# Attention and feed-forward layer on one core: normalisation steps of the projection chunks moved later in the order of steps

## The chip, the cores and the metric

The kernel runs on one core of one Trainium2 chip. The metric is the device time of one execution in microseconds, as the median of the runs shown. The profiled execution has a span (first to last instruction) and a time of its own.

## The reference, cut to what matters

The input `x` has 4 batches of 2048 tokens with 256 features, float32. Each batch goes through a strided attention block and a mixture feed-forward block:

```
xn  = layernorm(x) * g + b
qkv = xn @ w_in.T + b_in              # 16 heads of 16
o   = softmax(q k^T / 4, mask) v      # every 8th query sees all keys, the others see only themselves
x1  = x + o @ w_out.T + b_out
x2  = x1 + gelu(layernorm(x1) @ w1.T + b1) @ w2.T + b2     # 1024 hidden features
y   = layernorm(x + x2)
z   = layernorm(y + experts(y))       # top-1 of 8, low-rank part, 1024 hidden features, relu
```

A query that sees only itself gets its own `v` as attention output, so only 256 of 2048 queries of a batch (chunk 0 below) need scores.

## The kernel before

All engines walk through one list `STEPS`, written out by `build_steps`. An engine ignores the steps that have nothing for it and does its part of the others in the order of the list, with semaphores between the engines. So the list fixes the order of each engine's queue, and a step that is moved changes the place of its part on each engine that has one.

The tokens of a batch are cut into 8 chunks of 256 tokens (two tiles of 128), taken in the order `CHUNKS`; the text calls them by place, 0 to 7. A matmul in full precision is three matmuls (`three`: high by high, high by low, low by high part), so each operand exists as a high part (ScalarE) and a low part (VectorE or GpSimd). The steps of a chunk at place q:

- `pa`: VectorE takes the chunk's statistics (L1228, L1231, L1233: two `bn_stats`, two `bn_aggr`, one add); GpSimd turns the variance into 1/sqrt (L869), which waits for VectorE.
- `pb`: VectorE normalises, `xn <- xin` (L1242, two `tensor_scalar` 128x256, from SBUF to SBUF). It waits for L869.
- `pt`: TensorE transposes `xn` (L1482), ScalarE writes the high part `xt..h` (L978), VectorE the low part `xt..l` (L1248).
- `pk`: TensorE multiplies for the keys (12 matmuls 128x256), ScalarE writes the high part `kst` (L990), VectorE the low part (L1255).
- `pv` 0 and 1: TensorE multiplies for the values and the self-attention output, 6 matmuls 128x512 for each tile.
- `xc`: GpSimd adds rows, `x1o <- xin` (L880) and `xin <- xin` (L884), `tensor_tensor` 128x512. L884 waits until `pb` of the same chunk has read `xin`.
- `vx`: ScalarE copies the values to `vals` (L999), VectorE adds the self-attention output to `x1o` (L1265), GpSimd adds `x1o` into `xin` (L891).
- `stk`, `stx`, `ldx`: SyncE issues the stores and loads.

`pt` of the next chunk and `pv` of this one are interleaved: `piece` writes the steps of a place in three parts. In batch 0 the first 17 parts come with no other work between them ("rounds" below: one round is the time from one chunk to the next). After that, and in batches 1 to 3, parts are laid between the items of feed-forward blocks: an item is `up` (6 or 7 matmuls 128x512 and the activation), `dn` (12 matmuls 128x256) and `ev` (ScalarE writes `hid..h`, GpSimd `hid..l`, L927). Two parts go with an item. In batches 1 to 3 item 7 takes four: the last part of place 4, and all three of place 5, with the two transposes `tn` (L1578, TensorE; L1036, ScalarE; L1335, VectorE, `turned..l`) of the next block between them and nothing of the feed-forward. Both `tn` use the same PSUM bank, so the second waits for L1335 of the first. `l2a` and `l2b` (VectorE, L1161 to L1182, `x1in`) prepare that block ahead of its `tn`; GpSimd's 1/sqrt for these is L912, and the final normalisation of a finished expert block is GpSimd's `tensor_scalar` L918.

Of the kernel before, what the change touches and what calls it, by code (L numbers as in the profile page):

```python
# [25 lines left out]
NA = NT // AT  # L26
# [29 lines left out]
CHUNKS = [2, 3, 4, 5, 6, 7, 0, 1]  # L56
# [23 lines left out]
def build_steps():  # L80

    steps = []
    put = steps.append
# [22 lines left out]
    def piece(b, q, part):  # L106
        c = CHUNKS[q]
        if part == 0:
            if q + 1 < NA:
                put(("pb", b, CHUNKS[q + 1]))  # L110
            put(("pk", b, c))
            if q and CHUNKS[q - 1]:
                put(("stx", b, CHUNKS[q - 1]))
            elif q:
                put(("stq", b))
        elif part == 1:
            put(("pv", b, c, 0))
            put(("stk", b, c))
            if q + 2 < NA:
                put(("pa", b, CHUNKS[q + 2]))  # L120
            if c:
                put(("xc", b, c))
        else:
            if q + 1 < NA:
                put(("pt", b, CHUNKS[q + 1]))
            put(("pv", b, c, 1))
            put(("vx", b, c))
            if c == 0:
                put(("pq", b))
            if q and q + XB - 1 < NA:  # L130
                put(("ldx", b, CHUNKS[q + XB - 1]))

# [34 lines left out]
    def projection(b):  # L167
# [4 lines left out]
        if b == 0:  # L172
            k = blocks[0]
            for j in range(17):
                piece(*todo.pop(0))
                for s in {8: [("l2l", k)], 11: [("l2a", k)], 13: [("l2b", k)], 14: [("tn", k, 0)], 15: [("tn", k, 1)]}.get(j, []):
                    put(s)
            share = [2] * 4
        else:
            k = blocks[1]  # L180
            for j, s in enumerate(out_chain(b - 1)):
                extra.setdefault(j, []).extend(s)
            for j, s in {3: [("l2l", k)], 5: [("l2a", k)], 6: [("l2b", k)]}.items():
                extra.setdefault(j, []).extend(s)
            share = [2] * 7 + [4] + [2] * 4
        n = FT * len(blocks)
        ended = None
        for j in range(n):
# [7 lines left out]
            if now:  # L196
                piece(*now.pop(0))
# [5 lines left out]
            if now:  # L203
                piece(*now.pop(0))
# [1440 lines left out]
```

## Time and profile before

| | |
|---|---|
| median of 3 runs | 1577.34 us (1571.21 to 1577.48) |
| profiled execution | 1577.34 us, span 1575.5 us |
| mean granted TensorE clock | 0.971 |
| TensorE busy (matmul) | 1467.2 us, 93% |
| TensorE busy (weight load) | 1082.4 us, 69% |
| VectorE, ScalarE, GpSimd busy | 831.5 us (53%), 729.3 us (46%), 653.6 us (41%) |
| chain that ended last | TensorE 72%, VectorE 10%, GpSimd 4%, ScalarE 4% |

Busy shares are over the whole span; a stage can have another limit than the mean. In the profile PE is TensorE, PEld its weight load, DVE VectorE, ACT ScalarE, POOL GpSimd. `fp32r` is the reduced-precision float in which the parts are held. TensorE's end times are modelled; spans on POOL are rough.

### The profile page before, as it was taken

How to read it: one execution, taken by the hardware profiler on the slowest of the kernel's cores; microseconds unless marked ns; L12 is line 12 of the kernel's file. 1: busy time of each engine (PE TensorE's matmuls, PEld its weight loads, DVE VectorE, ACT ScalarE, POOL GpSimd, SP SyncE). 2: the span in 40 equal slices, each digit the busy share in tenths (PEclk: the TensorE clock that was granted, in tenths of full speed). 3: DMA queues.
4: the chain of work that ended last, by engine and by line, in shares of the span. 5: the costliest groups of instructions: out<-in, count | busy, mean ns of one | idle time of the engine just before them, and what ended most of it. 6: DMA issues, size and time to landing. Idle time of an engine off the chain costs nothing.

```text
span 1575.5 us, 26420 instructions
## 1 busy us (share of the span) xinstructions
PE 1467.2 (93%) x10166; PEld 1082.4 (69%) x10166; DVE 831.5 (53%) x1786; ACT 729.3 (46%) x1071; POOL 653.6 (41%) x536
## 2 busy tenths in 40 slices
PE   4799999999999999999999999999999999999866
PEld 3587755568878666568878765567888865566765
DVE  6655466636555465545655566454746555552320
ACT  3244455553434554454444555454444455455322
POOL 1463321328745313146764422233864431313444
PEclk9999999999999999999999999999999999999978
DMA  7565122205651223103672131311672213210100
GB/s 182 167 190 121 35 60 59 64 19 186 194 122 47 51 52 71 32 32 118 205 165 72 34 73 26 70 41 49 199 205 67 75 37 60 50 24 14 54 14 14
DMA packets 102973, 132.08 MB, mean 84 GB/s; under 512 B 18888, under 2 KB 79248, under 8 KB 99728
## 3 DMA queue, kind: packets, MB, share of 16 engines
q1 hardware_dynamic: 102848, 130.39, 30.7%
q8 instruction: 81, 1.33, 0.4%
q14 instruction: 44, 0.36, 0.1%
HBM read 68.87 MB, written 61.36 MB: 83 GB/s over the span
## 4 chain that ended last, share of the span: by engine, by line
PE 72%; DVE 10%; POOL 4%; ACT 4%; SPq 3%; issue 3%; DMA 3%; POOLq 0%; DVEq 0%; ACTq 0%
PE ps L1366 18%; PE ps L1368 14%; PE ps L1367 14%; PE ps L1542 6%; PE ps L1531 6%; PE ps L1516 5%; DVE mx L1279 3%; PE ps L1587 2%; PE ps L1578 2%; PE ps L1606 2%; ACT gel L1065 2%; SPq L743 1%; PE ps L1548 1%; DMA k_d<-kst 1%; POOL rows L918 1%
## 5 line engine op out<-in xcount | busy, mean ns | idle before, releaser
L1279 DVE TENSOR_REDUCE mx<-ps 128x2 f32<-128x1024 f32 x256 | 313.2, 1223 | 246.6 <-PE ps L1516 245.6
L1029 ACT ACTIVATE prob<-ps 128x1024 f32<-128x1024 f32 x256 | 262.3, 1025 | 219.9 <-PE ps L1531 219.8
L927 POOL TENSOR_TENSOR hid0l<-gel,hid0h 128x512 fp32r<-128x512 f32 x86 | 112.2, 1305 | 222.8 <-ACT hid0h L1071 222.8
L927 POOL TENSOR_TENSOR hid2l<-gel,hid2h 128x512 fp32r<-128x512 f32 x85 | 110.7, 1303 | 215.1 <-ACT hid2h L1071 215.1
L927 POOL TENSOR_TENSOR hid1l<-gel,hid1h 128x512 fp32r<-128x512 f32 x85 | 110.7, 1302 | 214.3 <-ACT hid1h L1071 214.3
L1063 ACT ACTIVATE gel<-ps,cols 128x512 f32<-128x512 f32 x128 | 88.2, 689 | 199.2 <-PE ps L1368 190.8
L1542 PE MATMUL ps<-prob,vals 128*32 128x256 f32 x2048 | 165.7, 396 | 2.2 <-ACT prob L1029 2.2
L1531 PEld LDWEIGHTS ps<-qslot,kslot 50*128 50x128 f32 x1024 | 77.2, 187 | 82.0 <-issue 55.9
L1531 PE MATMUL ps<-qslot,kslot 50*128 50x256 f32 x1024 | 130.3, 333 | 3.3 <-ACT prob L1029 3.3
L1065 ACT ACTIVATE gel<-ps 128x512 f32<-128x512 f32 x128 | 76.4, 597 | 115.3 <-PE ps L1606 113.5
L1516 PE MATMUL ps<-kslot,qslot 48*128 48x512 f32 x512 | 113.1, 438 | 13.3 <-DVE mx L1279 10.7
L1348 DVE TENSOR_TENSOR rows<-rows,ps 128x512 f32<-128x512 f32 x64 | 42.0, 684 | 92.9 <-PE ps L1368 92.9
L912 POOL TENSOR_TENSOR rstd<-vare,mhalf 128x4 f32<-128x4 f32 x48 | 51.2, 1067 | 87.1 <-DVE vare L1175 85.3
L1542 PEld LDWEIGHTS ps<-prob,vals 128*32 128x32 f32 x2048 | 40.6, 108 | 64.2 <-ACT prob L1029 25.8
L918 POOL TENSOR_SCALAR rows<-rows,mv,rstd 128x256 f32<-128x256 f32 x64 | 78.2, 1233 | 0.1
L1366 PE MATMUL ps<-turned1h,wih 128*128 128x512 f32 x144 | 68.2, 474 | 1.4 <-ACT gel L1065 1.4
L1516 PEld LDWEIGHTS ps<-kslot,qslot 48*128 48x128 f32 x512 | 48.8, 187 | 29.4 <-DVE mx L1279 18.3
L1366 PE MATMUL ps<-turned0h,w1h 128*128 128x512 f32 x144 | 60.8, 422 | 3.5 <-DVE turned0l L1335 3.4
L923 POOL TENSOR_TENSOR rows<-rows,wob 128x1024 f32<-128x1024 f32 x16 | 38.3, 2396 | 60.2 <-PE ps L1578 60.2
L1368 PE MATMUL ps<-turned1h,wil 128*128 128x512 f32 x144 | 59.6, 414 | 0.0
L1367 PE MATMUL ps<-turned1l,wih 128*128 128x512 f32 x144 | 59.5, 413 | 0.0
L869 POOL TENSOR_TENSOR arstd<-avare,mhalf 128x2 f32<-128x2 f32 x32 | 23.5, 735 | 82.5 <-DVE avare L1233 82.3
(230 smaller groups left out, 3978.6 us busy)
## 6 DMA issues: line engine op xcount, KB each, us to landing
k_d<-kst SPq DMA_DIRECT2D x192, 128.0 KB
kslot<-k_d SPq DMA_DIRECT2D x64, 384.0 KB
xin<-in_L_attn_x SPq DMA_DIRECT2D x32, 256.0 KB, 4.0
x1in<-x_d SPq DMA_DIRECT2D x16, 512.0 KB, 6.4
rows<-xs_d SPq DMA_DIRECT2D x16, 512.0 KB, 5.4
out<-rows SPq DMA_DIRECT2D x16, 512.0 KB, 4.9
y_d<-rows SPq DMA_DIRECT2D x15, 512.0 KB, 3.1
rows<-y_d SPq DMA_DIRECT2D x15, 512.0 KB, 4.3
```

Of the source, the lines that this page charges most:

```text
L918: nc.gpsimd.tensor_scalar(y[:, i, :], y[:, i, :], mv[:, k % 2, i, 0:1], rstd[:, k % 2, i:i + 1], ALU.subtract, ALU.mult).then_inc(final_do ...
L927: nc.gpsimd.tensor_tensor(hid[i % RING][1][:], gel[i % 2][:], hid[i % RING][0][:], ALU.subtract).then_inc(lo_done, 1)
L1029: nc.scalar.activation(prob[(n - 1) % 2][:].rearrange("p e i q -> p (e i q)"), ps[:, 0:2, :].rearrange("p a n -> p (a n)"), ACT.Exp).then_ ...
L1063: nc.scalar.activation(gel[i % 2][:], ps[:, UP, :], ACT.Gelu, bias=cols[:, B1C + f:B1C + f + 1]).then_inc(act_done, 1)
L1065: nc.scalar.activation(gel[i % 2][:], ps[:, UP, :], ACT.Relu).then_inc(act_done, 1)
L1279: nc.vector.tensor_reduce(best[:, :, j % NQ], ps[:, MX:MX + 2, :], AX.X, ALU.max).then_inc(maxr_done, 1)
L1366: mm(o, l[0], r[0], start=start, stop=False, skip_group_check=True)
L1367: mm(o, l[0], r[1], start=False, stop=False, skip_group_check=True)
L1368: return mm(o, l[1], r[0], start=False, stop=stop, skip_group_check=True)
L1516: last = mm(ps[:, MX + e, :], qslot[p % SLOTS][half, P * t:P * t + P], kslot[p % SLOTS][half, 512 * piece:512 * piece + 512], start=True, ...
L1531: last = mm(ps[:, e, QW * i:QW * i + QW], kslot[p % SLOTS][half, at:at + P], qslot[p % SLOTS][half, :], start=True, stop=True)
L1542: last = mm(ps[at:at + PR, OUT, 0:QW], vals[:, v:v + PR], prob[(n - 1) % 2][:, e, i, :], start=kk == 0, stop=kk == KK - 1)
```

## The change

Two steps change their place in `piece`. `pb` of place q+1 goes from the head of part 0 of place q to the end of its part 1, behind `pk`, the first `pv` and `xc`. `pa` of place q+2 goes from part 1, ahead of `xc`, to part 2, behind `vx`. Neither step has a part on TensorE, ScalarE or SyncE: the queues of these three engines stay as they were, and only VectorE's (L1228 to L1233, L1242) and GpSimd's (L869) change. The number of instructions stays the same.

```
     def piece(b, q, part):
         c = CHUNKS[q]
         if part == 0:
-            if q + 1 < NA:
-                put(("pb", b, CHUNKS[q + 1]))
             put(("pk", b, c))
             if q and CHUNKS[q - 1]:
                 put(("stx", b, CHUNKS[q - 1]))
             elif q:
                 put(("stq", b))
         elif part == 1:
             put(("pv", b, c, 0))
             put(("stk", b, c))
-            if q + 2 < NA:
-                put(("pa", b, CHUNKS[q + 2]))
             if c:
                 put(("xc", b, c))
+            if q + 1 < NA:
+                put(("pb", b, CHUNKS[q + 1]))
         else:
             if q + 1 < NA:
                 put(("pt", b, CHUNKS[q + 1]))
             put(("pv", b, c, 1))
             put(("vx", b, c))
             if c == 0:
                 put(("pq", b))
+            if q + 2 < NA:
+                put(("pa", b, CHUNKS[q + 2]))
             if q and q + XB - 1 < NA:
                 put(("ldx", b, CHUNKS[q + XB - 1]))
```

## Rows read from the trace of the kernel before

**Rows 1.** Busy time by stage (window, length, engines with counts, granted clock, DMA), projection of batch 1.

```profile
330.00:410.00 80.00, 78.79 (x542) 66.14 (x535) 45.25 (x114) 37.46 (x65) 50.63 (x44) 1.00 0.42 137
```

**Rows 2.** Timeline of VectorE, one round of batch 0 (start, length, instruction, idle before).

```profile
62.51 0.75 DVE L1228 BATCH_NORM_STATS2 astats<-xin 128x6 f32<-128x256 f32 x2 [1.35 <-DMA xin<-in_L_attn_x]
...
65.84 0.69 DVE L1265 TENSOR_TENSOR x1o<-x1o,ps 128x512 f32<-128x512 f32 x1 [1.50 <-POOL x1o L880]
66.45 2.36 DVE L1242 TENSOR_SCALAR xn<-xin,amv,arstd 128x256 f32<-128x256 f32 x2
68.73 0.86 DVE L1255 SCALAR_TENSOR_TENSOR kst<-ps,cols,kst 128x256 fp32r<-128x256 f32 x2
69.52 0.74 DVE L1228 BATCH_NORM_STATS2 astats<-xin 128x6 f32<-128x256 f32 x2
...
70.65 0.68 DVE L1248 TENSOR_TENSOR xt0l<-ps,xt0h 128x512 fp32r<-128x512 f32 x1
72.83 0.69 DVE L1265 TENSOR_TENSOR x1o<-x1o,ps 128x512 f32<-128x512 f32 x1 [1.50 <-POOL x1o L880]
```

**Rows 3.** Timeline of GpSimd, the same round.

```profile
65.95 1.28 POOL L884 TENSOR_TENSOR xin<-xin,brow 128x512 f32<-128x512 f32 x1
67.38 1.28 POOL L891 TENSOR_TENSOR xin<-xin,x1o 128x512 f32<-128x512 f32 x1
70.82 0.71 POOL L869 TENSOR_TENSOR arstd<-avare,mhalf 128x2 f32<-128x2 f32 x1 [2.16 <-DVE avare L1233]
71.50 1.30 POOL L880 TENSOR_TENSOR x1o<-xin,crow 128x512 f32<-128x512 f32 x1
```

**Rows 4.** Timeline of TensorE and ScalarE, the same round.

```profile
68.96 0.63 PE L1482 MATMUL ps<-ident,xn 128*128 128x128 f32 x4 [0.64 <-DVE xn L1242]
...
69.62 0.60 ACT L978 ACTIVATE xt0h<-ps 128x512 fp32r<-128x512 f32 x1 [2.60 <-PE ps L1482]
...
71.03 0.60 ACT L999 ACTIVATE vals<-ps 128x512 f32<-128x512 f32 x1 [0.81 <-PE ps L1368]
...
71.48 0.36 PE L1366 MATMUL ps<-xt0h,wah 128*128 128x256 f32 x1 [0.49 <-DVE xt0l L1248]
...
73.17 0.84 ACT L990 ACTIVATE kst<-ps,cols 128x256 fp32r<-128x256 f32 x2 [1.55 <-PE ps L1368]
```

**Rows 5.** Busy time in a wait of TensorE in batch 0.

```profile
78.50:81.40 2.90, 0.00 (x0) 0.00 (x0) 2.83 (x9) 0.60 (x1) 2.02 (x2) 0.85 0.50 147
```

**Rows 6.** Timeline of VectorE, projection of batch 1: place 1, then item 7.

```profile
358.05 0.87 DVE L1255 SCALAR_TENSOR_TENSOR kst<-ps,cols,kst 128x256 fp32r<-128x256 f32 x2
...
391.28 2.39 DVE L1182 TENSOR_SCALAR x1in<-x1in,mv,rstd 128x256 f32<-128x256 f32 x4
...
395.11 0.69 DVE L1335 TENSOR_TENSOR turned0l<-ps,turned0h 128x512 fp32r<-128x512 f32 x1 [0.25 <-ACT turned0h L1036]
395.72 2.11 DVE L1242 TENSOR_SCALAR xn<-xin,amv,arstd 128x256 f32<-128x256 f32 x2
397.75 0.86 DVE L1255 SCALAR_TENSOR_TENSOR kst<-ps,cols,kst 128x256 fp32r<-128x256 f32 x2
```

**Rows 7.** Timeline of TensorE, projection of batch 1: place 2, then item 7.

```profile
361.17 0.60 PE L1482 MATMUL ps<-ident,xn 128*128 128x128 f32 x4
...
395.91 0.61 PE L1578 MATMUL ps<-ident,x1in 128*128 128x128 f32 x4
...
397.98 0.63 PE L1482 MATMUL ps<-ident,xn 128*128 128x128 f32 x4
```

**Rows 8.** Timeline of GpSimd, item 7 of batch 1.

```profile
396.33 1.35 POOL L927 TENSOR_TENSOR hid2l<-gel,hid2h 128x512 fp32r<-128x512 f32 x1
```

**Rows 9.** Timeline of VectorE, later in batch 1, beside GpSimd's final normalisation.

```profile
424.28 2.44 DVE L1182 TENSOR_SCALAR x1in<-x1in,mv,rstd 128x256 f32<-128x256 f32 x4 [1.12 <-POOL rstd L912]
```

**Rows 10.** Timeline of GpSimd, the same stretch.

```profile
424.21 1.30 POOL L927 TENSOR_TENSOR hid1l<-gel,hid1h 128x512 fp32r<-128x512 f32 x1
425.50 5.08 POOL L918 TENSOR_SCALAR rows<-rows,mv,rstd 128x256 f32<-128x256 f32 x4
```

More of the change, by code:

```diff
@@ L108, in piece @@
         if part == 0:
-            if q + 1 < NA:
-                put(("pb", b, CHUNKS[q + 1]))
             put(("pk", b, c))
@@ L118, in piece @@
             put(("stk", b, c))
-            if q + 2 < NA:
-                put(("pa", b, CHUNKS[q + 2]))
             if c:
                 put(("xc", b, c))
+            if q + 1 < NA:
+                put(("pb", b, CHUNKS[q + 1]))
         else:
@@ L129, in piece @@
                 put(("pq", b))
+            if q + 2 < NA:
+                put(("pa", b, CHUNKS[q + 2]))
             if q and q + XB - 1 < NA:
```

## The prediction

> **What bounds the kernel now.** I read the page first (TensorE busy 93% of the span), then the busy time by stage, then the timelines of each engine in the two places where the moved steps run. There are two kinds of place.
>
> In the projections of batches 1 to 3 TensorE is the bound: it is busy 78.79 of 80 us at full clock [rows 1], and in the two later batches the same stretch reads much alike. Nothing can be won there; anything that makes TensorE wait is added to the end.
>
> In the rounds of batch 0 TensorE is not the bound. The reader can close a cycle over VectorE and GpSimd: L1265 at 65.84, +0.61 L1242, +2.28 L1255, +0.79 L1228 (`pa`), +1.30 L869 on GpSimd, +0.68 L880, +1.33 L1265 at 72.83 [rows 2, 3]. That is 6.99 us a round, and each step begins when the one before has ended. One of the rounds also has a wait of 1.35 us for a load [rows 2].
>
> The cycle holds something else that must be seen. The pair L1242 takes 2.36 us; alone it takes 0.73 or so. Meanwhile GpSimd runs L884 until 67.23 and L891 until 68.66, and the pair ends at 68.81 [rows 2, 3]: each of the two VectorE instructions ended only after one GpSimd instruction had ended. The same at 424.28: the first of four L1182 starts beside L927, and the four take 2.44 us [rows 9, 10]. At 395.72 the pair ends at 97.83, just behind L927's 397.68 [rows 6, 8]. Instructions that read PSUM (L1265, L1248, L1255) keep their 0.7 to 0.9 us beside GpSimd work. So I call it a held port: `tensor_scalar` from SBUF to SBUF waits for the running `tensor_tensor` of GpSimd, and two in a row wait for two.
>
> **The change part by part.** TensorE, ScalarE and SyncE keep their queues. No instruction is added or removed. What moves is VectorE's and GpSimd's order.
>
> *`pa` later.* It was ahead of L880 on GpSimd (L869 waits for VectorE, and L880 behind it) and ahead of L1248 on VectorE. Behind `vx` it holds neither: the wait of L1265 for L880 (1.50 us, [rows 2]) goes, and the load has a part more time, so the 1.35 us go too. In exchange what follows `vx` stands behind 1.13 us of statistics (69.52 to 70.65), and L869 stands behind L891.
>
> *`pb` later.* Ahead of `pt` of the same chunk there are now `pk`, ScalarE's `kst`, L1255 and only then L1242. And on GpSimd `xc` has just been released, so L880 and L884 run where the pair wants the port.
>
> *Rounds of batch 0.* Let the transposes `pt` start at 0. From [rows 4]: L978 at +0.66. L1248 at +1.31 (no statistics ahead of it any more), `pk` 0.83 later at +2.14, `kst` 1.69 later at +3.83. L1255 follows ScalarE's 0.84 at +4.71 and takes 0.79; the pair can start at +5.50. With a free port it takes 0.73, and `pt` follows 0.15 later: a round of 6.4 us. GpSimd: `vals` at +2.07, L1265 at +2.77, L891 at +3.54 to +4.82, L869 to +5.50, L880 from +5.50 to +6.80, L884 from +6.94 to +8.22. It is a tie. If L880 has the port first, the pair ends at about 8.35 and the round is 8.5 us; if the first L1242 slips in, only the second is held, by L880, and the round is 7.1 us. I take 8.5: GpSimd ran two instructions back to back in the row nearest to it, L884 then L891, and both were waited for. Three rounds: 3 x 8.5 less (3 x 6.99 + 1.35) = +3.2 us; with 7.1 it is -1.0, with 6.4 it is -3.1. Before the first round `pb` now stands behind L1255: +0.8. The later rounds of batch 0, mixed with `l2a`, `l2b` and first items, I take as unchanged, from -1 to +2. Batch 0: +4.0 us, from -3 to +6.
>
> *Items of batches 1 to 3, all but item 7.* Between `pk` and `pt` of the next chunk lie an `up`, a `dn` and a `pv`: over 4 us of TensorE work. At place 1 L1255 was done near 358.8 [rows 6], and `pt` comes at 361.17 [rows 7]; a pair held twice takes 2.36. It just fits. No term, 0 to 0.3 us each.
>
> *Item 7.* Here `pk`, `tn`, `pv` and `pt` come with nothing else between, and `pt` already follows the pair at once: 397.83, 397.98 [rows 6, 7]. Three terms:
> - `l2b` (391.28 to 393.67) feeds the first `tn`. It loses 1.13 us of statistics in front of it and could start near 390.15, but L927, L880 and L884 now run there without L869 between: three holds of 1.3 and one free instruction, to 394.5. Plus 0.8 us; 0 if the port is free, since TensorE has other work until then.
> - `pa` (1.13 us) now stands ahead of L1335 of the first `tn`, at 395.11 after 0.25 us of waiting [rows 6]: it moves to 396.0, and the second `tn`, which needs its bank, from 395.91 [rows 7] to 396.7. Plus 0.8, in front of the next term.
> - `pb`. The second `tn` at 396.7, ScalarE 0.66 later and 0.60 long, L1335 to 398.65. L1255 is done by then. The pair starts at 398.7. GpSimd: L869 (0.71) now comes ahead of L927, so L927 runs 397.0 to 398.35, L880 to 399.65, L884 99.8 to 101.1. Two holds: the pair ends at 101.2, `pt` at 101.35 instead of 397.98, +3.4 us with the second term in it. With a free port: 98.7 + 0.73 + 0.15 = 99.6, +1.6.
>
> Per batch 3.4 + 0.8 = 4.2 us, from 1.6 to 4.2; three batches 12.6, from 4.8.
>
> **A rule against the row.** GpSimd's L918 (`tensor_scalar`) runs from 425.50 on, and three of the four L1182 pass beside it: the four end at 426.72 [rows 9, 10]. So I let L918 hold nothing; `pb` of place 4 in item 5 falls beside it. The Trainium skill, "GPSIMD Engine Reference", section "Specifications", says GpSimd's SBUF interfaces are shared with VectorE, with contention for VectorE instructions in a 2-port mode or with two SBUF inputs. Read for every GpSimd instruction alike, that would hold `pb` of place 4 too, for up to 0.3 us past its `pt`, and the sum would be 1 us higher.
>
> **Sum.** 4.0 + 12.6 = +16.6 us on the profiled execution's 1577.34 us, which is also the median: 1594 us.
>
> **Rivals.**
> - *The port is free where the pair comes.* GpSimd finishes `xc` before the pair or starts it after. Against it: L880 and the pair are released in the same stretch in every place I worked out. For it: the tie above, and GpSimd's times are rough. Batch 0: 0.8 - 1.0 = -0.2 (or -2.3); item 7: 4.8. 1577.3 + 4 = 1581 us, 1579 to 1586.
> - *The clock falls in the rounds.* `pk` ends about +3.8 and the `pv` behind it takes 1.6 (from the transposes' end to `vals` in [rows 4], roughly), so with 8.5 us a round TensorE waits from +5.4 to +8.5, 3.1 us. In a wait of 2.90 us the granted clock read 0.85 [rows 5], so it fell to 1.2 GHz before the wait ended. While it lasts, `pk` (1.69) and a `pv` (1.6) take twice as long: 3.3 us more in a round, half of that over three rounds, +5: 1599 us. The Trainium skill, "TensorE: Matmul & The Clock Gate", section "HAM oscillation", describes a loop that waits in each round and so pays the slow clock in each. The trace shows it once, by the row above.
> - *Not slower.* The relief of the 6.99 us cycle is all that counts: rounds of 6.4 us, L1265 no longer waits for L880, no load is waited for: 0.8 - 3.1, and another 2 in the later rounds, -4: 1573 us. It is decided in item 7: if `pt` there is late by less than 1.4 us a batch (3 x 1.4 = 4.2), this side wins. By my times it is late by 1.6 even with a free port.
> - *It does nothing.* Both moves stay inside waits that exist anyway: 1577 us. Against it: in item 7 there is no wait to hide in.
>
> **How the numbers follow.** Chances: forecast 0.47 (1588 to 1600), free port 0.23, clock 0.10, not slower 0.12, nothing 0.08. Range 1575 to 1603 us: it takes in the free port and the clock, and leaves out half of "not slower" and a clock that costs more. A measurement of this kernel can tell about 0.5% (8 us: below 1569.5 or above 1585.2) from no change. Slower: 0.47 + 0.10 + half of the free port, 0.68. Within: the rest of the free port, nothing, half of "not slower", 0.25. Faster: 0.07.
>
> **What would show it.** In item 7 of each later batch, TensorE waiting 2 to 4 us for `xn` at L1482, where there was none. Pairs L1242 of 2.1 us and more beside L880 and L884 in nearly all places. L1265 no longer waiting for L880, L1228 no longer for the load. Rounds of batch 0 of 8 us or more. Wrong would be: short pairs, or TensorE's busy time in the window of [rows 1] as full as before.

## The result and the profile after

| | before | after |
|---|---|---|
| median of the runs | 1577.41 us (4 runs, 1571.21 to 1579.01) | 1602.87 us (4 runs, 1599.24 to 1605.33) |
| profiled execution | 1577.34 us | 1597.91 us, span 1596.1 us |
| mean granted TensorE clock, profiled execution | 0.971 | 0.974 |

The ratio is 1.0165, 95% interval 1.0143 to 1.0185: the changed kernel is slower by some 26 us. The forecast was +16.6 us, 1594 us. The direction was right; the size was 9 us short, and 1.0165 times 1577.34 is 1603.4 us, just past the range's end of 1603.

First the waits of TensorE over the whole span (total, times, longest), changed kernel, then kernel before:

```profile
PE ps L1482 <- DVE xn L1242: 36.5, 15, 7.0
PE ps L1578 <- DVE turned0l L1335: 4.8, 5, 1.4
```

```profile
PE ps L1482 <- DVE xn L1242: 10.0, 5, 7.0
```

26.5 us more of waiting of the transposes for `xn`, in ten more places. The page's groups say why. The first line is the chain's share by engine (VectorE had 10% before), the second the pair's group: 64 instructions with a mean of 955 ns, 796 before. The shortest of them took 0.40 us, and a pair in the clear takes 0.73 to 0.75, since its second instruction starts before the first is quite done.

```profile
PE 72%; DVE 15%; POOL 5%; ACT 4%; issue 3%; SPq 1%; DMA 0%; POOLq 0%; DVEq 0%; ACTq 0%
...
L1242 DVE TENSOR_SCALAR xn<-xin,amv,arstd 128x256 f32<-128x256 f32 x64 | 58.5, 955 | 5.2 <-POOL arstd L869 5.1
```

The places, by the start of the transposes `pt` (L1482) at places 1 to 7, read from the timelines of TensorE:

| | 1 | 2 | 3 | 4 | 5 | 6 | 7 |
|---|---|---|---|---|---|---|---|
| batch 0 before | 47.09 | 53.54 | 60.52 | 68.96 | 76.45 | 89.31 | 95.08 |
| batch 0 after | 47.96 | 56.53 | 66.72 | 75.29 | 85.47 | 95.18 | 103.65 |
| batch 1 before | 351.60 | 361.17 | 371.88 | 381.03 | 390.35 | 397.98 | 406.19 |
| batch 1 after | 359.56 | 369.45 | 380.20 | 389.36 | 400.66 | 411.46 | 419.70 |

Batch 0 is 8.6 us late at place 7. Within batch 1, place 2 adds 0.3 us, place 5 adds 2.0, place 6 (item 7) 3.2, the others nothing: 5.5. Batch 2 adds 5.4 in the same places. Batch 3 adds 7.3, since place 7 is another 1.6 late there.

**A round of batch 0.** VectorE of the changed kernel, the first round (start, length, instruction, idle before):

```profile
52.73 0.86 DVE L1255 SCALAR_TENSOR_TENSOR kst<-ps,cols,kst 128x256 fp32r<-128x256 f32 x2
53.63 2.75 DVE L1242 TENSOR_SCALAR xn<-xin,amv,arstd 128x256 f32<-128x256 f32 x2
...
60.92 0.69 DVE L1265 TENSOR_TENSOR x1o<-x1o,ps 128x512 f32<-128x512 f32 x1 [1.94 <-ACT vals L999]
```

GpSimd, the same stretch:

```profile
52.89 0.71 POOL L869 TENSOR_TENSOR arstd<-avare,mhalf 128x2 f32<-128x2 f32 x1
53.58 1.26 POOL L880 TENSOR_TENSOR x1o<-xin,crow 128x512 f32<-128x512 f32 x1
54.98 1.26 POOL L884 TENSOR_TENSOR xin<-xin,brow 128x512 f32<-128x512 f32 x1
```

L869 ends at 53.60 and frees two instructions at once: L880 behind it on GpSimd, and the pair on VectorE, which needs its result (L1255, ahead of the pair on VectorE, ends at the same moment, 53.59). The pair begins at 53.63 and ends at 56.38, L884's end (56.24) plus 0.14: both GpSimd instructions are waited for, 2.75 us where [rows 2] had 2.36. L1265 no longer waits for L880 but for ScalarE's `vals`, and no L1228 in the rounds waits for a load. What follows on TensorE:

```profile
56.53 1.09 PE L1482 MATMUL ps<-ident,xn 128*128 128x128 f32 x4 [3.32 <-DVE xn L1242]
66.72 0.63 PE L1482 MATMUL ps<-ident,xn 128*128 128x128 f32 x4 [2.60 <-DVE xn L1242]
75.29 0.63 PE L1482 MATMUL ps<-ident,xn 128*128 128x128 f32 x4 [3.33 <-DVE xn L1242]
85.47 0.63 PE L1482 MATMUL ps<-ident,xn 128*128 128x128 f32 x4 [3.81 <-DVE xn L1242]
...
103.65 1.09 PE L1482 MATMUL ps<-ident,xn 128*128 128x128 f32 x4 [2.59 <-DVE xn L1242]
```

Before, the row at 68.96 showed a wait of 0.64 [rows 4]. The first and the last transposes here take 1.09 us where the others take 0.63: they run at half clock. By stage (window, length, TensorE, weight load, VectorE, ScalarE, GpSimd with counts, granted clock, DMA):

```profile
54.00:106.00 52.00, 36.16 (x171) 30.05 (x172) 36.44 (x73) 15.75 (x28) 25.67 (x23) 0.84 0.57 183
56.00:62.00 6.00, 5.47 (x20) 4.92 (x21) 2.16 (x5) 1.20 (x2) 0.55 (x2) 0.50 0.49 154
```

From 56 to 62 the granted clock is 0.50, that is 1.2 of 2.4 GHz, after a wait of 3.32 us. It is back at full in the next round, and falls again: the rounds take 8.57, 10.19, 8.57 and 10.18 us. In the second of them ScalarE's `kst` comes late at the half clock, so the pair begins 0.7 us behind L880 and is held for less (2.14 us).

**Item 7 of batch 1.** VectorE, then GpSimd, then TensorE:

```profile
400.44 3.44 DVE L1182 TENSOR_SCALAR x1in<-x1in,mv,rstd 128x256 f32<-128x256 f32 x4
...
404.99 0.74 DVE L1228 BATCH_NORM_STATS2 astats<-xin 128x6 f32<-128x256 f32 x2
...
406.37 0.68 DVE L1335 TENSOR_TENSOR turned0l<-ps,turned0h 128x512 fp32r<-128x512 f32 x1
...
408.43 0.69 DVE L1335 TENSOR_TENSOR turned0l<-ps,turned0h 128x512 fp32r<-128x512 f32 x1 [0.37 <-ACT turned0h L1036]
409.04 2.27 DVE L1242 TENSOR_SCALAR xn<-xin,amv,arstd 128x256 f32<-128x256 f32 x2
```

```profile
407.22 1.30 POOL L927 TENSOR_TENSOR hid2l<-gel,hid2h 128x512 fp32r<-128x512 f32 x1
408.48 1.28 POOL L880 TENSOR_TENSOR x1o<-xin,crow 128x512 f32<-128x512 f32 x1
409.90 1.26 POOL L884 TENSOR_TENSOR xin<-xin,brow 128x512 f32<-128x512 f32 x1
```

```profile
400.66 0.63 PE L1482 MATMUL ps<-ident,xn 128*128 128x128 f32 x4 [1.81 <-DVE xn L1242]
404.02 0.63 PE L1578 MATMUL ps<-ident,x1in 128*128 128x128 f32 x4
407.11 0.66 PE L1578 MATMUL ps<-ident,x1in 128*128 128x128 f32 x4 [0.84 <-DVE turned0l L1335]
411.46 0.63 PE L1482 MATMUL ps<-ident,xn 128*128 128x128 f32 x4 [2.30 <-DVE xn L1242]
```

`l2b` (L1182) takes 3.44 us (2.39 before), `pa` holds up L1335 and with it the second `tn` (0.84), and the pair is held by L880 and L884 (2.27), so `pt` waits 2.30 us. Before, none of these waits was there [rows 7]. The wait of 1.81 us in the first line, place 5, is the one that the forecast does not have. On VectorE, where L1161 and L1171 belong to `l2a`:

```profile
396.04 1.39 DVE L1161 BATCH_NORM_STATS2 stats<-x1in 128x6 f32<-128x256 f32 x4
397.46 0.38 DVE L1171 BATCH_NORM_AGGREGATE mv<-stats 128x2 f32<-128x6 f32 x4
397.88 0.17 DVE L1175 TENSOR_SCALAR vare<-mv 128x4 f32<-128x4 f32 x1
397.96 0.87 DVE L1255 SCALAR_TENSOR_TENSOR kst<-ps,cols,kst 128x256 fp32r<-128x256 f32 x2
398.74 1.77 DVE L1242 TENSOR_SCALAR xn<-xin,amv,arstd 128x256 f32<-128x256 f32 x2
```

`l2a` and L1255 now stand ahead of the pair, and the pair itself is held, until 400.51; `pt` follows at 400.66.

**Why the profiled execution lost less.** Its time rose by 20.6 us, while the places above add up to more: +8.6 in batch 0, +10.1 by 136 us, and 5.5 + 5.4 + 7.3 in the later batches, 28.3. Matched matmul by matmul, the changed kernel catches up 7.7 us in four stretches between the projections: 2.3 us near 185 us, 1.5 near 635, 1.3 near 1005 and 2.6 near 1375 (in time of the kernel before). It catches up another 2.0 behind the items 7, and loses 2.1 in the last 90 us. In the four stretches the clock of the execution before read lower. The first of them, the kernel before and then the changed kernel (columns as above):

```profile
165.00:205.00 40.00, 36.66 (x247) 26.17 (x245) 18.82 (x33) 19.95 (x28) 12.85 (x10) 0.91 0.12 39
```

```profile
165.00:205.00 40.00, 36.69 (x242) 28.16 (x240) 21.10 (x42) 19.67 (x28) 16.27 (x12) 1.00 0.11 34
```

In the others (620 to 700, 940 to 1020 and 1360 to 1400 us) it read 0.96, 0.96 and 0.87 before, 0.98, 0.99 and 0.96 after. The change moves no step there, so this is taken as a difference of two executions and no gain. The changed kernel's median lies 5 us above its own profiled execution; its executions with a mean clock of 0.974 and 0.975 took 1596.2 to 1597.9 us, those with 0.967 to 0.969 took 1601.6 to 1605.3 us.

### The profile page after: what moved, and what is told of

It is laid out like the page before. It is cut to its first block, busy times and chain, and to the rows that moved or that the text cites. A ratio compares the mean times of both kernels' runs of the same rounds, so it can differ in the third digit from the quotient of the medians.

```text
span 1596.1 us, 26424 instructions
## 1 busy us (share of the span) xinstructions
PE 1467.0 (92%) x10166; PEld 1082.8 (68%) x10166; DVE 851.6 (53%) x1786; ACT 731.2 (46%) x1071; POOL 652.8 (41%) x536
## 4 chain that ended last, share of the span: by engine, by line
PE 72%; DVE 15%; POOL 5%; ACT 4%; issue 3%; SPq 1%; DMA 0%; POOLq 0%; DVEq 0%; ACTq 0%
PE ps L1366 18%; PE ps L1368 14%; PE ps L1367 14%; PE ps L1542 6%; PE ps L1531 6%; PE ps L1516 5%; DVE mx L1279 3%; POOL rows L918 2%; DVE xn L1242 2%; PE ps L1587 2%; PE ps L1578 2%; ACT gel L1065 2%; PE ps L1606 2%; DVE stats L1161 1%; PE ps L1548 1%
## 5 line engine op out<-in xcount | busy, mean ns | idle before, releaser
L927 POOL TENSOR_TENSOR hid0l<-gel,hid0h 128x512 fp32r<-128x512 f32 x86 | 112.0, 1302 | 218.7 <-ACT hid0h L1071 218.7
L927 POOL TENSOR_TENSOR hid1l<-gel,hid1h 128x512 fp32r<-128x512 f32 x85 | 110.7, 1302 | 214.4 <-ACT hid1h L1071 214.4
L927 POOL TENSOR_TENSOR hid2l<-gel,hid2h 128x512 fp32r<-128x512 f32 x85 | 110.6, 1301 | 214.5 <-ACT hid2h L1071 214.5
L912 POOL TENSOR_TENSOR rstd<-vare,mhalf 128x4 f32<-128x4 f32 x48 | 50.5, 1053 | 91.2 <-DVE vare L1175 89.5
L918 POOL TENSOR_SCALAR rows<-rows,mv,rstd 128x256 f32<-128x256 f32 x64 | 78.8, 1243 | 0.1
L891 POOL TENSOR_TENSOR xin<-xin,x1o 128x512 f32<-128x512 f32 x28 | 36.2, 1292 | 76.3 <-DVE x1o L1265 76.3
L1242 DVE TENSOR_SCALAR xn<-xin,amv,arstd 128x256 f32<-128x256 f32 x64 | 58.5, 955 | 5.2 <-POOL arstd L869 5.1
```

Source lines behind the costliest of these rows:

```text
L918: nc.gpsimd.tensor_scalar(y[:, i, :], y[:, i, :], mv[:, k % 2, i, 0:1], rstd[:, k % 2, i:i + 1], ALU.subtract, ALU.mult).then_inc(final_do ...
L927: nc.gpsimd.tensor_tensor(hid[i % RING][1][:], gel[i % 2][:], hid[i % RING][0][:], ALU.subtract).then_inc(lo_done, 1)
L1242: nc.vector.tensor_scalar(xn[t][:], xin[PLACE[c] % XB][:, t, :], amv[:, i, t, 0:1], arstd[:, i, t:t + 1], ALU.subtract, ALU.mult).then_inc ...
```

## The experiments

Each ratio is to the kernel before, run on the same chip, with its 95% interval; 0.001 is 1.6 us.

### One move at a time

Only `pb` moved; `pa` of place q+2 stays in part 1, ahead of `xc`:

```
             put(("stk", b, c))
+            if q + 2 < NA:
+                put(("pa", b, CHUNKS[q + 2]))
             if c:
                 put(("xc", b, c))
...
             if c == 0:
                 put(("pq", b))
-            if q + 2 < NA:
-                put(("pa", b, CHUNKS[q + 2]))
```

> Only pb moves. Held-port theory (the prediction's): pa and L869 keep their place ahead of xc, so GpSimd's L880 starts about 2 us later than in the changed kernel and the pair L1242, which now comes behind L1255 and pa, finds the port free in the rounds and in item 7: most pairs 0.7 to 0.8 us. A round is about 7.5 us; in item 7 the transposes pt come 2.5 us late (the pair waits for L1255, L1335 and 1.13 us of statistics). Total about +10 us, ratio 1.006. If order alone makes the loss and the port nothing, pb carries all of it: ratio 1.016 as in the changed kernel.

Measured: 1600.98 us, 1.0176 (1.0153 to 1.0198), as slow as both moves together and far above the 1.006 expected. It is the number that was given to the rival, order alone (1.016). The pairs tell the two apart, and they are short: the 64 instructions L1242 take 465 ns in the mean, against 955 in the changed kernel, and most pairs take 0.73 to 0.75 us. So this order costs as much without the hold, and the time of this run says nothing for the hold or against it. VectorE at place 4 of batch 1:

```profile
384.62 0.75 DVE L1228 BATCH_NORM_STATS2 astats<-xin 128x6 f32<-128x256 f32 x2 [2.83 <-DMA xin<-in_L_attn_x]
385.78 0.75 DVE L1242 TENSOR_SCALAR xn<-xin,amv,arstd 128x256 f32<-128x256 f32 x2
```

TensorE of the same kernel:

```profile
386.68 0.63 PE L1482 MATMUL ps<-ident,xn 128*128 128x128 f32 x4 [2.21 <-DVE xn L1242]
...
405.64 0.63 PE L1482 MATMUL ps<-ident,xn 128*128 128x128 f32 x4 [2.27 <-DVE xn L1242]
```

The pair is short here (0.75), as the held port says: L880 stands behind L869 of `pa`, so it is not released together with the pair. But the pair stands behind `pa` itself, behind its 1.13 us of statistics and behind a load that these wait for (2.83 us). The expectation had left out that second queue. It had also left out the clock: from `pt` of place 6 to that of place 7 it takes 9.80, 9.79 and 9.78 us in the three later batches, 8.21 or so before, and from place 4 to place 5 it takes 1.6 us more in two of them. At these five places the granted clock read 0.50.

Only `pa` moved; `pb` stays at the head of part 0:

```
         if part == 0:
+            if q + 1 < NA:
+                put(("pb", b, CHUNKS[q + 1]))
             put(("pk", b, c))
...
             if c:
                 put(("xc", b, c))
-            if q + 1 < NA:
-                put(("pb", b, CHUNKS[q + 1]))
```

> Only pa moves. Held-port theory: L880 stands right behind L869 and the pair L1242 waits for the same L869, so both start together and the pair is held by L880 and L884, 2.3 us or more in the rounds; rounds of 8.5 us and the half clock now and then, batch 0 +6. Item 7: second tn 0.8 late, pt 2 late, l2b up to 0.8, item 6 0.6: 3.4 a batch. Total about +16 us, ratio 1.010. If the late pb is what costs (it stands behind L1255) and pa is harmless: ratio within 0.3% of 1.

Measured: 1592.73 us, 1.0116 (1.0096 to 1.0136); 1.010 was expected. Batch 0 comes out as with both moves (`pt` at 47.59, 56.56, 66.75, 75.34, 84.17, 96.47, 104.90), which is more than the +6 expected there, and of the places of batch 1 item 7 alone adds more than 0.3 us. With `pa` behind `vx`, the pair waits for L869 wherever it stands, and is released together with GpSimd's next instruction. GpSimd and VectorE in the third round, where the pair is VectorE's next instruction behind the statistics and waits for L869:

```profile
72.39 1.26 POOL L880 TENSOR_TENSOR x1o<-xin,crow 128x512 f32<-128x512 f32 x1
72.45 2.75 DVE L1242 TENSOR_SCALAR xn<-xin,amv,arstd 128x256 f32<-128x256 f32 x2 [0.82 <-POOL arstd L869]
```

The other two rounds read the same (L880 0.06 us ahead, pair 2.75). The two moves do not add: 1.0176 and 1.0116 alone, 1.0165 together.

### By batch

Both moves in batch 0 alone, and both in batches 1 to 3 alone (`b == 0` or `b` in the conditions of the moved steps; the first is shown):

```
         if part == 0:
+            if q + 1 < NA and not (b == 0):
+                put(("pb", b, CHUNKS[q + 1]))
...
-            if q + 1 < NA:
+            if q + 1 < NA and (b == 0):
                 put(("pb", b, CHUNKS[q + 1]))
```

> Both moves in batch 0 only. The two traces put +10 us there (rounds of 8.6 to 9.7 us with the half clock in them, and the pair of place 7 in the first items). Expected about +10 us, ratio 1.006; by the prediction's own sum for batch 0 it is +4, ratio 1.0025.

Measured: 1586.15 us, 1.0074 (1.0056 to 1.0092), +11.6 us. The forecast's +4.0 for batch 0 (1.0025) is outside the interval.

> Both moves in batches 1 to 3 only. The traces put 5.5, 5.4 and 7.3 us there: +17 us, ratio 1.011. By the prediction's own terms (item 7 alone) it is 12.6 us, ratio 1.008. If the two stages do not add up to the changed kernel's 1.0165, the granted clock elsewhere has a part in it.

Measured: 1593.43 us, 1.0117 (1.0091 to 1.0143), +18.4 us against the forecast's 12.6 (1.0080), also outside. The traces had said +10 and +17 us, and both hold. The two sum to 1.0191, both together gave 1.0165 (up to 1.0185): the difference of 4 us is within the noise of three measurements.

### The held port

L1242 walks the even elements and then the odd ones, in the changed kernel and in the kernel before:

```
+                        odd = lambda v: v.rearrange("p (n two) -> p two n", two=2)
-                        nc.vector.tensor_scalar(xn[t][:], xin[PLACE[c] % XB][:, t, :], ...)
+                        nc.vector.tensor_scalar(odd(xn[t][:]), odd(xin[PLACE[c] % XB][:, t, :]), ...)
```

> The changed kernel, with L1242 walking its 256 elements as even ones, then odd ones (the same numbers). Held-port theory: a tensor_scalar that does not stream adjacent elements from SBUF does not need the port, so the pairs take 0.7 to 1.3 us beside L880 and L884; rounds 6.4 to 6.9 us and no half clock in them, item 7 late by 1.6 us, item 6 by 0.8: +5 us on the kernel before, ratio 1.003. If the order alone costs (pb behind L1255), or the hold is for any tensor_scalar: ratio 1.015 or more, pairs as long as in the changed kernel.

Measured: 1603.22 us, 1.0189 (1.0161 to 1.0218). The pair in the rounds:

```profile
71.32 2.75 DVE L1243 TENSOR_SCALAR xn<-xin,amv,arstd 128x256 f32<-128x256 f32 x2
```

Still 2.75 us: another access pattern does not free it. The expectation, that a `tensor_scalar` with a stride needs no port (pairs of 0.7 to 1.3 us, ratio 1.003), is wrong. The run leaves open whether the hold or the order costs the time, as both were given 1.015 or more for it.

> The kernel before, with the same edit of L1242. Held-port theory: the step of 2.28 us in the cycle of batch 0 shrinks to 0.7 to 1.2, rounds of 5.5 to 6 us, -3 to -5 us in all; in the projections of batches 1 to 3 nothing, TensorE is full there. Ratio 0.997. If the hold is for any tensor_scalar: ratio 1, pairs of 2.3 us.

Measured: 1575.8 us, 1.001 (0.9992 to 1.0028), and the pairs are as long as before (798 ns for one in the mean, 796 before). The expected 0.997 is outside; the access pattern changes nothing that can be told.

In the changed kernel, L880 and L884 each as two halves of 128x256 (L880 is shown, L884 is cut in the same way):

```
-                    nc.gpsimd.tensor_tensor(x1o[(n - 1) % 2][:], x_c[:], crow[:, None, :].to_broadcast([P, AT, D]), ALU.add
-                                            ).then_inc(xc_done, 1)
+                    for t in range(AT):
+                        ins = nc.gpsimd.tensor_tensor(x1o[(n - 1) % 2][:, t, :], x_c[:, t, :], crow[:], ALU.add)
+                    ins.then_inc(xc_done, 1)
```

> The changed kernel, with GpSimd's L880 and L884 cut into two instructions of 128x256 each. Held-port theory: each VectorE instruction of a pair waits for at most one half (0.6 to 0.8 us) and not for a whole (1.3), so pairs of 2.3 to 2.75 us become about 1.5, and each place where TensorE waits for the pair (three rounds, place 7 of batch 0, items 6 and 7 of each later batch) gets about 1 us back: -8 to -10 us against the changed kernel, ratio 1.010 to 1.012. Order-alone theory: the pair comes too late anyway, behind L1255 and pa: ratio 1.015 to 1.018.

Measured: 1589.03 us, 1.0097 (1.0077 to 1.0117), where 1.010 to 1.012 was expected and 1.015 or more by order alone: 1.0165 - 1.0097, some 11 us, come back with the same work in the same order. VectorE in the first round, then at item 7 of batch 1:

```profile
53.12 1.54 DVE L1245 TENSOR_SCALAR xn<-xin,amv,arstd 128x256 f32<-128x256 f32 x2
...
405.00 1.28 DVE L1245 TENSOR_SCALAR xn<-xin,amv,arstd 128x256 f32<-128x256 f32 x2
```

GpSimd in the first round:

```profile
53.06 1.45 POOL L881 TENSOR_TENSOR x1o<-xin,crow 128x256 f32<-128x256 f32 x2
```

Two VectorE instructions still wait for two GpSimd instructions, which are now half as long: the pair takes 1.54 where it took 2.75. This is the strongest evidence for the held port, since it changes nothing but the length of GpSimd's instructions (and their number). The other 1.0097, 15 us, stay: the pair is still late by its place, and still held, though for less.

### The clock after the waits

In the changed kernel, 22 matmuls ahead of TensorE's wait for `xn` at places 2 to 5 and 7 of batch 0, into a PSUM bank that is free then (2 executions):

```
                     n = N("pt", b, a[1])
+                    if b == 0 and n in (3, 4, 5, 6, 8):
+                        for _ in range(22):
+                            mm(ps[:, 7, 0:D], wa[0][:, 0, 0:P], wa[0][:, 0, 0:D], start=True, stop=True)
                     pe.wait_ge(anorm_done, AT * n)
```

> The changed kernel, with 22 matmuls 128x256 into an unused PSUM bank ahead of the transposes of places 2 to 5 and 7 of batch 0, where TensorE would wait; they leave the output alone. If the half clock after the long waits costs 2 to 4 us in batch 0, the granted clock reads 1.00 from 54 to 106 us, the three rounds take 25.5 us and not 27.3, and the time is 2 to 4 us below the changed kernel's. If the pair alone sets the rounds, they stay at 27.3.

Measured: 1594.34 us, 1.013 (1.0097 to 1.0163); the interval overlaps the changed kernel's. TensorE and the window of the rounds:

```profile
56.38 0.65 PE L1485 MATMUL ps<-ident,xn 128*128 128x128 f32 x4 [0.68 <-DVE xn L1242]
64.96 0.66 PE L1485 MATMUL ps<-ident,xn 128*128 128x128 f32 x4 [0.68 <-DVE xn L1242]
73.52 0.66 PE L1485 MATMUL ps<-ident,xn 128*128 128x128 f32 x4 [0.68 <-DVE xn L1242]
```

```profile
54.00:106.00 52.00, 46.88 (x306) 40.34 (x305) 37.81 (x75) 17.95 (x33) 27.40 (x25) 1.00 0.62 195
```

With the gaps filled the clock stays at 1.00 and each of the three rounds takes 8.55 to 8.58 us; without, the one that begins at half clock takes 10.19.

The same with the later batches: as above for batch 0, with 14 such matmuls at item 7 of batches 1 to 3, all into the step's own bank:

```
+                    if b == 0 and n in (3, 4, 5, 6, 8) or b and n == 8 * b + 7:
+                        for _ in range(22 if b == 0 else 14):
+                            mm(ps[:, IN, 0:D], wa[0][:, 0, 0:P], wa[0][:, 0, 0:D], start=True, stop=True)
```

> The changed kernel with work added on TensorE alone: ahead of its wait for `xn`, TensorE runs 22 matmuls 128x256 into its own bank at five places of batch 0 and 14 of them at place 6 (item 7) of batches 1 to 3, where it waits 2.3 to 4 us anyway. The output is unchanged. Theory that the missed part of the forecast is in part the clock: the rounds stay at 8.58 us and full clock, the batch after item 7 loses no 1.6 us, and the time is 3 to 6 us under that of the changed kernel, a ratio of 1.012 to 1.0145 to the kernel before. Rival, that the clock in these places costs nothing beyond the waits: the ratio stays at 1.0165. A ratio over 1.018 would say that the added matmuls themselves stand in the way.

Measured: 1595.76 us, 1.0136 (1.0116 to 1.0156). In its trace `pt` starts in batch 0 at 47.57, 56.11, 64.69, 73.27, 82.58, 91.64 and 100.10: place 7 is 5.0 us later than before, not 8.6. From `pt` of place 6 to that of place 7 it takes 8.26 us in each of the three later batches; the changed kernel took 8.24, 8.24 and 9.80. At place 5 of batch 1, which had no filling, its transposes ran at half clock behind the wait of 1.81 us:

```profile
396.51 1.05 PE L1485 MATMUL ps<-ident,xn 128*128 128x128 f32 x4 [1.81 <-DVE xn L1242]
```

The traces show the clock's part place by place. In the time of the whole it is the step from 1.0165 to 1.0136, 4.6 us, as the theory gave, but the two intervals overlap, so the total is likely rather than settled. The mean granted clock of its five executions is 0.974 to 0.977, within what the kernel before had on the same chip (0.972 to 0.978), and the loss is still 1.0136, 21 us: most of the change's cost is waiting.

### Where in a batch

Both moves in batches 1 to 3, for places 6 and 7 alone, and for places 5 to 7 alone (`b and q + 1 >= 6`, `b and q + 2 >= 6` in the conditions; 5 for the second).

> Both moves only in batches 1 to 3 and only for places 6 and 7 (item 7 on); places 0 to 5 as before. If item 7 costs what the trace of the changed kernel shows there (the second tn 0.8 late, the pair L1242 behind it and held by L880 and L884: 3.1 to 3.3 a batch, and once 1.6 at place 7), it is +10 to +11 us, ratio 1.0065 to 1.007. By the prediction's terms item 7 is all there is in these batches: then it equals later_batches, 1.0117.

Measured: 1589.84 us, 1.0089 (1.006 to 1.0117). The interval holds both numbers that were given, 1.0065 to 1.007 and 1.0117, so the trace has to tell. TensorE at item 7 of batch 1:

```profile
394.06 0.63 PE L1582 MATMUL ps<-ident,x1in 128*128 128x128 f32 x4 [1.05 <-DVE x1in L1186]
397.15 0.66 PE L1582 MATMUL ps<-ident,x1in 128*128 128x128 f32 x4 [0.84 <-DVE turned0l L1339]
401.49 0.64 PE L1486 MATMUL ps<-ident,xn 128*128 128x128 f32 x4 [2.28 <-DVE xn L1246]
```

All three terms of the forecast's item 7 are there: the first `tn` waits for `l2b`, the second for L1335, `pt` for the pair. From `pt` of place 5 (389.58) it is 11.91 us, 7.63 before: 4.3 us for a forecast of 4.2. Behind it, the granted clock in the next 4 us:

```profile
401.40:405.40 4.00, 3.91 (x13) 3.18 (x14) 0.69 (x1) 1.25 (x3) 0.00 (x0) 0.57 0.38 126
```

and place 7 comes another 1.6 us late, in batches 1 and 2. In batches 2 and 3 item 7 is 4.0 and 4.5 us longer.

> The same, for places 5 to 7. The trace of the changed kernel has the transposes of place 5 another 2.0 us late in each batch, because pa now stands ahead of the statistics l2a, of L1255 and of the pair. If that is the missed term, this is 6 us above from_6: ratio 1.010 to 1.011, and places 1 to 4 are left with 1 us for the three batches. If place 5 is late only through what comes before it (L918 later, place 4), it equals from_6.

Measured: 1586.32 us, 1.0066 (1.0045 to 1.0087). This was expected above the one before and is not: at place 5 of batch 1 it is 1.1 us late and at item 7 then 3.2 us, together the same 4.3. What is lost at place 5 is in part taken off item 7, since the first `tn` no longer waits for `l2b`. Moving places 1 to 4 as well, which is the version of batches 1 to 3 above, costs another 8 us by timing (1.0117, and the intervals do not touch). In the traces place 5 is then 2.0 late instead of 1.1 and place 2 0.3; why place 5 depends on the earlier places was not found, and these two make up 3.6 of the 8 us.

Both moves in batch 0 alone, for places up to 5 alone (`b == 0 and q + 1 <= 5`, `b == 0 and q + 2 <= 5`):

> The kernel before with both moves in batch 0 alone and there only up to place 5; places 6 and 7 as before. The moves in all of batch 0 measured 1.0074 (+11.6 us). Theory: some 6 us of it come from the start and the three rounds (+0.9 and +5.0 in the trace of the changed kernel), the rest from the pair of place 7 among the first items: ratio 1.0035 to 1.0055. Rival, that all of batch 0's loss is in the rounds: 1.0074. If the rounds' loss is taken up again by slack among the first items, 1.000 to 1.002.

Measured: 1581.83 us, 1.0054 (1.0034 to 1.0073), +8.5 us of the 11.6 that all of batch 0 gave; the intervals of the two overlap. Its `pt` at places 1 to 7 start at 47.98, 56.56, 66.64, 76.58, 87.19, 96.15 and 101.98. From place 6 to 7 it takes 5.83 us as before (5.77), where the changed kernel takes 8.47. So the pair of place 7 among the first items costs 2.6 us, and three of this execution's rounds took 9.94 to 10.61. The time is inside what was expected (1.0035 to 1.0055).

### Looking for a faster order

The kernel before with `xc` ahead of `pa`, and nothing else moved: L880 no longer waits for L869, and `pb` stays early.

```
             put(("stk", b, c))
-            if q + 2 < NA:
-                put(("pa", b, CHUNKS[q + 2]))
             if c:
                 put(("xc", b, c))
+            if q + 2 < NA:
+                put(("pa", b, CHUNKS[q + 2]))
```

> The kernel before, with pa and xc exchanged in part 1 and pb left at the head of part 0. L880 no longer stands behind L869, and L869 still comes a whole round ahead of its pb. The cycle of 6.99 us is cut at two places (L1265 no longer waits for L880, the pair is held by L891 alone): rounds of 5.5 to 6 us, -3 to -5 us in batch 0, nothing in the later projections, which are full: ratio 0.997. If the place of pa behind xc is what costs in the changed kernel, this is slower by 0.3% or more.

Measured: 1573.62 us, 0.9997 (0.9982 to 1.0011). `pt` of place 7 of batch 0 comes at 90.48 instead of 95.08, and the pairs take 1.7 us, but a gain of the whole can't be told, and the expected 0.997 is outside the interval. In its trace the lead of 4.6 us is not lost: the profiled execution took 1573.88 us, 3.5 less than the one before, at the same mean clock of 0.971. The median of the clock over its 12 executions is 0.972, against 0.975 for the kernel before on the same chip, so a lower clock may have taken the gain; that is not shown.

The same with L880 and L884 in halves:

> The same, with L880 and L884 in halves: shorter holds, at the price of one more GpSimd start each (two times 28). Ratio 0.995 to 0.998; if GpSimd's start costs more than the holds, above xc_first.

Measured: 1572.84 us, 0.999 (0.9977 to 1.0003): no change that can be told. No version was clearly faster than the kernel before.

## Why the prediction was right in direction and short in size

The mechanism held, and three terms of the sum were too small. The later rounds and first items of batch 0, put at 0, cost 3.8 us in the trace. The half clock behind the waits, kept out of the sum as a rival of 0.10, belongs into it, at 1.6 us a fall. Place 5 of the later batches, put at 0 to 0.3, adds 2.0 us a batch, 1.0 net of what it takes off item 7. The parts, one by one:

**The bound in the two kinds of place: right.** TensorE had no slack in the later projections, and each wait of `pt` at item 7 is in the time. In the window of [rows 1] TensorE is now busy 74.69 us instead of 78.79.

**The held port: right.** Pairs took 2.14 to 2.75 us in the rounds and 2.27 at item 7; halving GpSimd's instructions nearly halved them. The "tie" in the rounds is none: the pair needs L869, and L880 stands right behind L869 on GpSimd, so in the rounds the pair can never come first. L880 was ahead by 0.05, 0.69 and 0.06 us in the three rounds. The rival "the port is free" (1581 us) is out for this reason. The forecast took the right side, but because L884 and L891 stood back to back in [rows 3] and not for this reason, so here it was in part lucky. It was too wide in one point: "nearly all places" were to have pairs of 2.1 us and more, and 16 of the 32 pairs have them, against 9 before.

Against the rule that was weighed, the row decided rightly. The kernel before has a place where L869 releases a pair and L918 at once (GpSimd, then VectorE):

```profile
685.22 4.88 POOL L918 TENSOR_SCALAR rows<-rows,mv,rstd 128x256 f32<-128x256 f32 x4
685.26 0.98 DVE L1242 TENSOR_SCALAR xn<-xin,amv,arstd 128x256 f32<-128x256 f32 x2 [0.82 <-POOL arstd L869]
```

The pair takes 0.98 us, 0.25 more than in the clear, where beside L880 and L884 it takes 2.75. The Trainium skill, "GPSIMD Engine Reference", section "Specifications", names contention on shared SBUF interfaces; in these traces it is there beside GpSimd's `tensor_tensor` of 128x512 (2.75 us) and all but absent beside its `tensor_scalar` (0.98).

**Rounds of batch 0, 8.5 us each: right at full clock, short as a term.** Measured 8.57, and with the gaps filled 8.55 to 8.58 in all three. But the forecast took +3.2 us for three of them and it was 27.3 us (47.96 to 75.29) against 21.9, +5.5 us. 1.6 us of that is the clock: the round from 56.53 began at half clock. The forecast kept the clock apart, as a rival with a chance of 0.10. That was a mistake of construction: the rival needed nothing but the forecast's own wait of some 3 us, so it was a term of the likeliest case. Its price was too high, +5 in three rounds, since in these three rounds the clock fell once. The other 0.6 us are in the base, which I had put at 22.3, and in the rounds' last tenth.

**The later rounds and first items of batch 0, taken as 0: the largest miss.** Place 5 and place 7 add 2.7 us each (10.18 - 7.49 and 8.47 - 5.77), place 6 gives 3.2 back (9.71 against 12.86), and by 136 us another 1.5 is lost. With the waits filled place 5 took 9.31 (73.27 to 82.58), so 0.9 of its 2.7 us is the clock. What place 6 gives back is in part the clock too: in the kernel before it read 0.51 from 80.5 to 87.4 us, in the changed one 0.50 from 86.5 to 89.9 alone. In the sum batch 0 is +10.1 in the trace and +11.6 by timing, for a forecast of +4.0. The same cycle was there to be worked out: `pb` behind L1255, held by two GpSimd instructions. At place 7 of batch 0 these are L927, the items' own.

**Start of batch 0, +0.8: cannot be told.** The profiled executions differ by 0.87, with a wait of 1.15 us ahead of `pt` that was not there before. But in the executions of kernels whose batch 0 is as before, `pt` of place 1 starts anywhere from 45.95 to 48.01. **Relief of L1265 and L1228: right**: both waits went, and were worth less than the pair's lateness.

**Items other than item 7: right for all places but one.** Place 2 adds 0.3, places 3, 4 and 7 nothing. Place 5, costed at 0 to 0.3, adds 2.0 us: L1161, L1171 and L1255 stand ahead of the pair there. The work over which the pair was to be hidden had been counted at place 1, where no `l2a` is; the forecast did not repeat the count at the place where `l2a` runs.

**Item 7, 4.2 us a batch: right.** 4.3 alone. In the full change it is 3.2, since place 5 has already taken a part of the slip; the two together are 5.2 (2.0 + 3.2), not 6.3.

**The sum of the later batches: short by a third.** 12.6 forecast, 18.2 in the trace (5.5 + 5.4 + 7.3), 18.4 by timing. Place 5 is about 1 us net a batch (5.2 - 4.2), place 2 0.3, and the rest is the clock after the wait of 2.3 us at item 7, +1.6 where it falls. It fell in one of three batches of the changed kernel's profiled execution and in two of three of the kernel with places 6 and 7 alone, which would also fit that the changed kernel's times spread by up to 10 us. The Trainium skill, "TensorE: Matmul & The Clock Gate", section "HAM oscillation", describes a loop of bursts and waits in which each wait brings the slow clock back. Here it came back at four of the five waits of 2.59 to 3.81 us in batch 0 and at some of those of 2.3 us at item 7, and at place 5 of batch 1 a wait of 1.81 us brought it back in one execution (the transposes of 1.05 us) and not in another (0.63).

**"Not slower" and "it does nothing": out.** The deciding point named was a lateness of 1.4 us a batch in item 7; it was 3.2.

What stays open: how the loss splits between clock and waits in the median execution, as opposed to the profiled ones. The filled kernel says some 5 us for the clock and 21 for the rest, with overlapping intervals. Open too is how places 1 to 4 of the later batches come to cost 8 us once places 5 to 7 are moved.

## What to carry to other kernels

A step that is moved later on one engine should be checked for what releases it: when the same instruction also releases the neighbour's next instruction on a shared resource, the two collide each time, and it is no coin toss. Where stalls of TensorE like those here are part of the forecast, the half clock behind them belongs into the same case, at about 1.6 us for each fall as measured in this kernel; here it fell at most waits over 3 us and at some of those of 1.8 to 3. A total that matches a rival's number does not yet speak for the rival: the kernel with `pb` alone moved hit it with pairs that were hardly ever held. A term taken as zero because other work hides it has to be counted at each place with its own neighbours, above all where another block's steps share the queue.

## What the runs showed of the hardware

- A VectorE `tensor_scalar` from SBUF to SBUF (128x256, 0.40 us alone) starts and then stands until GpSimd's running `tensor_tensor` of 128x512 ends, one for one: a pair took 2.75 us beside two of 1.26, and 1.54 beside halves. Walking with a stride of two elements changed nothing (2.75). Beside GpSimd's `tensor_scalar` L918 a pair took 0.98. GpSimd's small `tensor_tensor` L912 (128x4, 1.24 us) held nothing: at 137.46 in the kernel before, four L1182 beside it took 1.38 us together, 0.40 to 0.41 each.
- Instructions that read PSUM kept their time beside the same GpSimd work (L1248 and L1265 0.69 beside L884, L1335 0.69 beside L927).
- TensorE's granted clock read 0.50 from 56 to 62 us, behind a wait of 3.32 us that ended at 56.53, and the round of matmuls took 10.19 us instead of 8.57. At waits of 1.8 to 2.6 us it fell in some places and not in others. Useless matmuls in the waits kept it at 1.00, and the three rounds then agreed within 0.03 us.
